# A decoder layer on 8 cores: extra matmuls ahead of two waits in each batch of the cross-attention

## The chip, the cores and the metric

The kernel runs on the 8 cores of one Trainium2 chip. Each core computes 4 of the 32 batch entries, with all weights, and no core talks to another. The time is that of one execution on the device, taken on the slowest core, in microseconds (us). Cores 0 to 3 are one die, 4 to 7 the other.

## The reference

One pre-norm decoder layer in float32: causal self-attention with rotary positions, cross-attention to a context of 361 rows, and a soft mixture of experts. Each part is added to x.

```python
x = x + _L0_attn_ref(_layernorm(x), Wq, Wk, Wv, Wo)                 # (32, 100, 256), 16 heads of 16
x = x + _L0_xattn_ref(_layernorm(x), ctx_1024, ctx_1024, ...)       # keys: (32, 361, 256)
x = x + _L0_ffn_ref(_layernorm(x), ...)                             # 8 experts, 128 slots each, hidden 1024
...
scores = jnp.einsum('bhld,bhsd->bhls', q, k) * SCALE                # the cross-attention
weights = jax.nn.softmax(scores, axis=-1)
out = jnp.einsum('bhls,bhsd->bhld', weights, v)
```

## The kernel before

A core's program has two parts. The first, `attention_and_routing`, does both attentions and the router's logits for its 4 batch entries (called batches 0 to 3 below); the second, `experts`, runs the 8 experts one after the other. The change is in the first.

The first part is a software pipeline that is written out by hand. Each engine (TensorE as `pe`, VectorE as `dve`, ScalarE as `act`, GpSimd as `pool`, SyncE as `sp`, which issues most DMAs) has its own list of stages, each with a lag in steps and a place within a step (tables `sa`, `xa`, `rt`). `stages` sorts each step's entries by place and emits them in that order, so every engine's instructions stand in one fixed order, and engines meet only at semaphores. A step of the pipeline holds different stages of several batches.

The cross-attention of a batch takes two passes over its scores. The first finds each query row's maximum: for each of 16 heads `c_scores(b, h)` (line 745) makes one matmul of 362 columns into one of the two banks `p_s[0]`, `p_s[1]`, and `c_find_max` (line 1054, VectorE) reduces it. `c_transpose_max` (line 743) turns the 16 columns of maxima, `c_make_shift` (line 1060) lays them out as `c_shift`, which lies in the tile `t_sin`, and `place_shift` (line 508, SyncE) copies them by DMA into `qm_hi`, as extra rows of the queries. The second pass makes the scores again, transposed and already shifted: 12 units, `c_scores_t(b, u)` (line 761), two matmuls of 200 columns each into `p_e[0]` or `p_e[1]`, which `c_exponentiate` (line 1280, ScalarE) turns into `eT`; `c_weigh_values` (line 785) multiplies the values by them, in matmuls of 100 columns on 32 columns of the array.

Within a step the first pass of batch b and the second pass of batch b - 1 are interleaved on TensorE, with the self-attention of later batches, the query projection of the next batch, the output projection of the one before and the router's logits. The first of the 16 scores of a batch waits for the maximum of head 14 of the batch before (the bank must be free) and for the queries and keys that SyncE has placed by DMA (`c_place_q`, line 503; `place_k`, line 523). The first of the 12 units waits for the DMA of `place_shift`.

At the very end of the first part the kernel already has matmuls whose result nobody reads: `spare_products` (line 822), 5, 3 and 4 products of 512 columns into `p_o`, in the routing of the last batch.

Of the kernel before, what the change touches and what calls it, by code (L numbers as in the profile page):

```python
# [19 lines left out]
H, DK = 16, 16  # L20
P = 128
# [81 lines left out]
def attention_and_routing(nc, x_dram, ctx_dram, w, consts, p, x, ident, snT_store, xnT_hi, xnT_lo, xn_tokens, first):  # L103


    with ExitStack() as ctx:
# [4 lines left out]
        UNITS = NT * NK  # L111
# [21 lines left out]
        snT_hi, snT_lo = (t[:].rearrange("p (c n) -> p c n", c=DC) for t in snT_store)  # L133
# [88 lines left out]
        def kp(b, j, n=1):  # L222

            return k_halves[b][j // HALF][:, j % HALF:j % HALF + n, :]
# [10 lines left out]
        def qp(b):  # L235

            return qm_hi[:, (B + b) % 3].rearrange("p t a s -> p (t a s)").rearrange("p (j c) -> p j c", j=PAIRS)
# [9 lines left out]
        p_s = [p_s2[:, i, :] for i in range(2)]  # L247
        p_e2 = pb("p_e2", [P, 2, 512])
        p_e = [p_e2[:, i, :] for i in range(2)]
        p_o = pb("p_o", [P, 512])  # L250
# [78 lines left out]
        def on_hi(b, n):  # L329

            return (9 * (in_turn(b) - 1) + n) * 16

        c_s_made = sem("c_s_made")
        c_max_ready = sem("c_max_ready")
# [3 lines left out]
        c_e_ready = sem("c_e_ready")  # L338
# [42 lines left out]
        def in_turn(b):  # L381

            return b // 2 + 1
# [161 lines left out]
        def _(pe):  # L545
            def three_passes(to, pairs):

                for n, (a, b) in enumerate(pairs):
                    mm = pe.matmul(to, a, b, start=n == 0, stop=n == len(pairs) - 1)
                return mm  # L550

            def rows_by_weights(xT_hi, xT_lo, w_hi, w_lo, rows, cols):
                return [(a[:, c, rows], m[:, c, cols]) for c in range(DC)
                        for a, m in ((xT_hi, w_hi), (xT_lo, w_hi), (xT_hi, w_lo))]
# [12 lines left out]
            def project_qk(b):  # L567
                pe.wait_ge(s_xnT_rounded, b + 1)
                pe.wait_ge(s_xnT_left, b + 1)
                if b:  # L570
                    pe.wait_ge(s_v_ready, b)
                for n, (xT, m) in enumerate(rows_by_weights(s_xnT_hi, s_xnT_lo, w_qkv_hi, w_qkv_lo, every, slice(0, 2 * D))):
                    if b == 0 and n % 3 == 0:
                        pe.wait_ge(w_left, W_QK0 + n // 3)
                    mm = pe.matmul(p_q[0:S, 0:2 * D], xT, m, start=n == 0, stop=n == 5)
                mm.then_inc(qk_made, 1)

            def s_project_v(b):
                pe.wait_ge(rot_terms, 3 * b + 3)
                if b == 0:  # L580
                    pe.wait_ge(w_left, W_SV)
                three_passes(p_q[0:S, 0:D], rows_by_weights(s_xnT_hi, s_xnT_lo, w_qkv_hi, w_qkv_lo, every,
                                                            slice(2 * D, 3 * D))).then_inc(s_v_made, 1)
# [82 lines left out]
            def s_project_out(b):  # L666
                pe.wait_ge(s_oT_rounded, b + 1)
                pe.wait_ge(s_oT_left, b + 1)
                if b == 0:
                    pe.wait_ge(w_left, W_O)  # L670
                three_passes(p_t[0:S, 0:D], rows_by_weights(oT_hi, oT_lo, w_o_hi, w_o_lo, every,
                                                            every)).then_inc(s_out_made, 1)
# [70 lines left out]
                pe.transpose(p_x[:, 0:S], c_nmax, ident[0:S, 0:S]).then_inc(c_maxT_made, 1)  # L743

            def c_scores(b, h):
                if h == 0:
                    pe.wait_ge(c_q_hi_placed[b % 2], on_hi(b, 8))
                    pe.wait_ge(c_q_lo_placed[b % 2], 4 * 16 * in_turn(b))
                    if b == 0:
                        pe.wait_ge(filled, PAIRS_FILLED)  # L750
                    pe.wait_ge(c_k_placed, PLACED[b])
                if b == 0 and h == 0:
                    pe.wait_ge(s_max_ready, NT * B)
                    pe.wait_ge(c_v_ready, NK * B)
                if h >= 2 or b:
                    pe.wait_ge(c_max_ready, H * b + h - 1)
                j, i = divmod(h, 2)
                pe.matmul(p_s[h % 2][0:S, 0:SCP], qp(b)[0:3 * KH, j, i * S:(i + 1) * S], kp(b, j)[0:3 * KH, 0, :],  # L758
                          start=True, stop=True).then_inc(c_s_made, 1)

            def c_scores_t(b, u):
                t, n = divmod(u, NK)
                if u == 0:
                    pe.wait_ge(c_q_hi_placed[b % 2], on_hi(b, 9))
                if u >= 2 or b:
                    pe.wait_ge(c_e_ready, UNITS * b + u - 1)
                else:
                    pe.wait_ge(s_e_ready, NT * B)
                keys = slice(KEY0[n], KEY0[n] + KEYS[n])
                for i in range(2):  # L770
                    mm = pe.matmul(p_e[u % 2][0:KEYS[n], 2 * S * i:2 * S * (i + 1)], kp(b, 2 * t + i)[0:SK, 0, keys],  # L771
                                   qp(b)[0:SK, 2 * t + i, :], start=True, stop=True)
                mm.then_inc(c_sT_made, 1)
# [45 lines left out]
                    mm = pe.transpose(p_x[:, i * P:(i + 1) * P], slots[:, e, c * P:(c + 1) * P], ident[:])  # L819
                mm.then_inc(snT_made, 1)  # L820

            def spare_products(n):
                for _ in range(n):
                    pe.matmul(p_o[:], snT_hi[:, 0, 0:P], snT_hi[:, 0, 0:512], start=True, stop=True)

            def transpose_xn(b):
                if b == B - 1:
                    spare_products(5)
                pe.wait_ge(xn_ready, b + 1)
                if b:  # L830
                    pe.wait_ge(firstT_ready, b)
                else:
                    pe.wait_ge(c_q_left, 2 * B)
                    pe.wait_ge(c_q_rounded, 2 * B)
                for c in range(DC):
                    mm = pe.transpose(p_q[:, c * S:(c + 1) * S], xn_tokens[:, b, c * P:(c + 1) * P], ident[0:S, 0:S])
                mm.then_inc(xnT_made, 1)

            def first_logits(b):
                if b == B - 1:  # L840
                    spare_products(3)
                pe.wait_ge(xnT_left, b + 1)
                pe.wait_ge(xnT_rounded, b + 1)
                if b == 0:

                    pe.wait_ge(snT_left, DC)
                    pe.wait_ge(snT_rounded, DC)
                cols = slice(b * S, (b + 1) * S)
                three_passes(p_q[:, AT_L:AT_L + S], [(a[:, c, 0:P], t[:, c, cols]) for c in range(DC) for a, t in (
                    (snT_hi, xnT_hi), (snT_lo, xnT_hi), (snT_hi, xnT_lo))]).then_inc(first_made, 1)  # L850

            def first_transpose(b):
                pe.wait_ge(first_softmax, 3 * b + 3)
                pe.wait_ge(first_exps, 2 * b + 2)
                pe.transpose(p_q[0:S, AT_T:AT_T + P], dispatch[:, b, :], ident[:]).then_inc(firstT_made, 1)
                if b == B - 1:
                    spare_products(4)

            def token_logits(b):

# [14 lines left out]
            for t in range(NT):  # L875
# [5 lines left out]
                          (c_transpose_o, 2, xa["o"]), (c_project_out, 2, xa["out"]), (c_transpose_xn, -1, xa["xn"]),  # L881
                          (project_q, -1, xa["q"]), (c_transpose_q, -1, xa["qT"])]
            cross_part += [(of(c_scores, h), 0, xa[f"mx{h}"]) for h in range(H)]
            cross_part += [(of(c_scores_t, u), 1, xa[f"st{u}"]) for u in range(UNITS)]

            cross_part += [(of(c_weigh_values, u), 2 if u == UNITS - 1 else 1, xa[f"pv{u}"]) for u in range(UNITS)]
            route_part = [(transpose_xn, 0, rt["xn"]), (first_logits, 0, xa["back"] + 0.001), (first_transpose, 0, xa["out"] + 0.001)]

            route_part += [(only(turn, token_logits, b), 0, place) for b, ((turn, place), _) in enumerate(FILLING)]
# [5 lines left out]
        def _(dve):  # L895
# [241 lines left out]
            def find_max(b):  # L1137
# [20 lines left out]
                          (normalise, -1, rt["scale"]), (first_max, 0, xa["back"] + 0.001),  # L1158
                          (invert_first_sum, 0, xa["o"] + 0.002)]
            route_part += [(only(turn, find_max, b), 0, place) for b, (_, (turn, place)) in enumerate(FILLING)]  # L1160
            stages([(0, self_part), (CONTEXT, context_part), (CROSS, cross_part), (ROUTE, route_part)], *STEPS)

# [808 lines left out]
```

## Time and profile before

| | |
|---|---|
| median of 3 runs, lowest, highest | 416.69, 416.56, 416.97 us |
| the profiled execution | 417.98 us; span of its slowest core (core 3) 416.2 us |
| spans of cores 0 to 7 | 412.1, 410.3, 412.0, 416.2, 412.5, 414.3, 415.0, 410.7 us |
| mean granted TensorE clock of cores 0 to 7 | 0.938, 0.942, 0.939, 0.934, 0.939, 0.935, 0.935, 0.949 |
| busy on core 3 | TensorE 90%, VectorE 63%, ScalarE 53%, GpSimd 30% |

The experts begin at 193 us on core 3 and take the rest; there TensorE is busy nearly all the time at a granted clock of 1.0. The cross-attention lies between about 85 and 190 us. "Granted clock" is the share of TensorE's full 2.4 GHz that the chip let it have in a stretch: the records of this kernel show 1.0, and 0.5, which is 1.2 GHz; a value in between is a mean over both. Times in rows are counted from the start of a core's span.

### The profile page before, as it was taken

The page shows a single profiled execution, that of the slowest core. Times are in us where ns is not written, and L with a number is a line of the kernel's source. Part 1 is how long each engine was busy: PE and PEld are TensorE (multiplying, and loading weights), DVE is VectorE, ACT ScalarE, POOL GpSimd, SP SyncE. Part 2 cuts the span into 40 slices and gives each one's busy share as a digit, 9 for nine tenths or more (in the row PEclk, how much of TensorE's full clock was granted, in tenths as well). Part 3 has the DMA queues.
Part 4 walks back from the last instruction along what each step waited for, and adds up shares of the span by engine and source line. Part 5 has one row for each costly group of instructions (what it writes and reads, how often), then busy time and mean ns, then how long its engine had stood idle before and what let it go on. Part 6 is the DMA issues. An engine that isn't in the chain of part 4 may idle for free.

```text
span 416.2 us, 7287 instructions; the slowest of 8 cores (410.3 to 416.2 us)
## 1 busy us (share of the span) xinstructions
PE 374.4 (90%) x2704; PEld 322.7 (78%) x2704; DVE 263.9 (63%) x513; ACT 220.2 (53%) x410; POOL 126.5 (30%) x160
## 2 busy tenths in 40 slices
PE   2676988977879897997999999999999999999995
PEld 1564777855667675766899898998999989989894
DVE  4654566567565756168866668567676686667734
ACT  3442444753344444544764946828559376494750
POOL 8942314275040200001052061340611604206430
PEclk9999999979686858689999999999999999999999
DMA  7857346332530200021503232132122230330001
GB/s 165 244 128 131 99 122 179 76 111 60 122 75 12 64 6 11 2 102 25 190 1 115 101 102 61 55 114 102 26 89 102 101 115 2 115 103 0 2 0 41
DMA packets 17980, 34.04 MB, mean 82 GB/s; under 512 B 8144, under 2 KB 12472, under 8 KB 15768
## 3 DMA queue, kind: packets, MB, share of 16 engines
q1 hardware_dynamic: 17432, 32.74, 27.5%
q0 software_dynamic: 512, 0.82, 0.8%
q8 instruction: 22, 0.36, 0.4%
q14 instruction: 14, 0.11, 0.1%
HBM read 23.63 MB, written 0.41 MB: 58 GB/s over the span
## 4 chain that ended last, share of the span: by engine, by line
PE 51%; DVE 1%; issue 1%
PE ex_p_e L1635 22%; PE ex_p_h L1620 21%; PE ex_p_c L1651 3%; PE ex_p_l L1583 2%; PE ex_p_x L1601 2%; PE ex_p_l L1601 2%; PE ex_p_l L1591 1%; DVE ex_slots_lo L1710 0%; DVE ex_y L1746 0%; PE ex_p_c L1645 0%; DVE x_all L1753 0%; DVE ex_eo L1742 0%; DVE ex_inv L1751 0%; DVE ex_eo L1756 0%; DVE w_store L1733 0%
## 5 line engine op out<-in xcount | busy, mean ns | idle before, releaser
L1620 PE MATMUL ex_p_h<-ex_slots_hi,w_store 128*128 128x512 f32 x256 | 79.7, 392 | 0.0
L1635 PE MATMUL ex_p_e<-ex_w_hi,ex_h_hi 128*128 128x256 f32 x256 | 72.5, 283 | 0.0
L1635 PE MATMUL ex_p_e<-ex_w_hi,ex_h_lo 128*128 128x256 f32 x256 | 71.9, 281 | 0.0
L1635 PE MATMUL ex_p_e<-ex_w_lo,ex_h_hi 128*128 128x256 f32 x256 | 71.9, 281 | 0.0
L1718 DVE TENSOR_TENSOR ex_h_lo<-ex_h,ex_h_hi 128x512 fp32r<-128x512 f32 x64 | 43.3, 697 | 21.6 <-ACT ex_h_hi L1827 21.6
L1620 PEld LDWEIGHTS ex_p_h<-ex_slots_hi,w_store 128*128 128x128 f32 x256 | 47.5, 188 | 9.2
L1826 ACT ACTIVATE ex_h<-ex_p_h,b 128x512 f32<-128x512 f32 x64 | 44.2, 691 | 19.7 <-PE ex_p_h L1620 14.3
L1620 PE MATMUL ex_p_h<-ex_slots_lo,w_store 128*128 128x512 f32 x128 | 49.9, 390 | 0.0
L1635 PEld LDWEIGHTS ex_p_e<-ex_w_hi,ex_h_hi 128*128 128x128 f32 x256 | 48.3, 189 | 0.3
L1635 PEld LDWEIGHTS ex_p_e<-ex_w_hi,ex_h_lo 128*128 128x128 f32 x256 | 48.3, 189 | 0.3
L1635 PEld LDWEIGHTS ex_p_e<-ex_w_lo,ex_h_hi 128*128 128x128 f32 x256 | 48.3, 189 | 0.0
L1827 ACT ACTIVATE ex_h_hi<-ex_p_h,b 128x512 fp32r<-128x512 f32 x64 | 43.6, 682 | 0.0
L1054 DVE TENSOR_REDUCE k_rot<-p_s 100x1 f32<-100x361 f32 x64 | 32.5, 526 | 13.9 <-PE p_s L758 9.3
L1857 POOL CAST ex_combine_hi<-ex_combine 128x400 fp32r<-128x400 f32 x8 | 4.1, 517 | 113.4 <-ACT ex_combine L1811 113.4
L1866 POOL CAST ex_eo_hi<-ex_eo 128x258 fp32r<-128x258 f32 x30 | 27.7, 923 | 26.7 <-DVE ex_eo L1742 26.7
L1280 ACT ACTIVATE eT<-p_e 120x400 f32<-120x400 f32 (+1 forms) x48 | 22.9, 504 | 20.8 <-PE p_e L771 20.4
L1742 DVE TENSOR_TENSOR ex_eo<-ex_p_e,b 128x256 f32<-128x256 f32 x32 | 13.6, 425 | 30.5 <-PE ex_p_e L1635 30.5
L1620 PEld LDWEIGHTS ex_p_h<-ex_slots_lo,w_store 128*128 128x128 f32 x128 | 24.0, 188 | 5.5
L1868 POOL TENSOR_TENSOR ex_eo_lo<-ex_eo,ex_eo_hi 128x258 fp32r<-128x258 f32 x30 | 24.1, 803 | 2.4
L1733 DVE TENSOR_TENSOR w_store<-w_raw,w_store 128x2048 fp32r<-128x2048 f32 x8 | 21.6, 2704 | 0.0
L1826 ACT ACT_TABLE_LOAD x8 | 10.3, 1283 | 17.8 <-PE ex_p_e L1635 17.8
L1817 ACT ACTIVATE ex_slots_hi<-ex_p_x,gamma_col 128x512 fp32r<-128x512 f32 x8 | 5.5, 688 | 26.8 <-PE ex_p_x L1601 26.8
(283 smaller groups left out, 830.7 us busy)
## 6 DMA issues: line engine op xcount, KB each, us to landing
w_raw<-in_ffn_w_dram SPq DMA_DIRECT2D x16, 1024.0 KB, 4.9
qm_hi<-c_q_hi SPq DMA_DIRECT2D x32, 50.0 KB, 2.0
shared<-in_ctx_t_dram SPq DMA_DIRECT2D x4, 362.0 KB, 5.1
k_store<-c_k_hi SPq DMA_DIRECT2D x16, 90.5 KB, 2.1
b<-in_ffn_b_dram SPq DMA_DIRECT2D x8, 128.0 KB, 2.9
w_raw<-in_ffn_slots_dram SPq DMA_DIRECT2D x1, 1024.0 KB, 6.5
qm_hi<-s_q_hi SPq DMA_DIRECT2D x16, 50.0 KB, 2.8
qm_lo<-s_q_lo SPq DMA_DIRECT2D x16, 50.0 KB, 2.2
```

Source lines behind the costliest of these rows:

```text
L1054: dve.tensor_reduce(c_nmax[:, h:h + 1], p_s[h % 2][0:S, 0:SC], X, ALU.max, negate=True).then_inc(c_max_ready, 1)
L1280: act.activation(eT[0:nk, u % ER].rearrange("k h q -> k (h q)"), p_e[u % 2][0:nk, 0:HP * S], ACT.Exp).then_inc(c_e_ready, 1)
L1601: mm = pe.matmul(to[:, b * P:(b + 1) * P], xn_tokens[:, b, c * P:(c + 1) * P], dispatchT[:, b, :], start=True, stop=True)
L1620: mm = pe.matmul(p_h[m % 3][:, 0:R], w[:, c, cols], a[:, c, :], start=n == 0, stop=n == 3 * DC - 1)
L1635: mm = pe.matmul(p_e[b % 2][:, 0:D], a[:, m, rows], w[:, m, :], start=m == 0 and n == 0, stop=m == HC - 1 and n == 2)
L1718: dve.tensor_tensor(h_lo[:, m, :], h[:, (HC * e + m) % 3, :], h_hi[:, m, :].bitcast(F32), ALU.subtract).then_inc(h_split, 1)
L1733: dve.tensor_tensor(first["w1_lo"][:], w1_raw[:].rearrange("p a b -> p (a b)"), first["w1_hi"][:].bitcast(F32), ALU.subtract).then_inc(w1_ ...
L1742: dve.tensor_tensor(eo[:, b, 0:D], p_e[b % 2][:, 0:D], b2[:, e % 2, :], ALU.add).then_inc(e_ready, 1)
L1826: act.activation(h[:, (HC * e + m) % 3, :], p_h[m % 3][:, 0:R], ACT.Gelu, bias=b1[:, e, m:m + 1]).then_inc(h_ready, 1)
L1827: act.activation(h_hi[:, m, :], p_h[m % 3][:, 0:R], ACT.Gelu, bias=b1[:, e, m:m + 1]).then_inc(h_ready, 1)
L1866: pool.tensor_copy(eo_hi[:, b, :], eo[:, b, :]).then_inc(eo_split, 1)
L1868: pool.tensor_tensor(eo_lo[:, b, :], eo[:, b, :], eo_hi[:, b, :].bitcast(F32), ALU.subtract).then_inc(eo_split, 1)
```

## The change

`spare_products` moves up among TensorE's helpers and takes the bank that it writes as an argument. Two calls are added. In front of the first score of batches 1, 2 and 3 come four matmuls of 512 columns into `p_s[0]`, after the wait for that bank and ahead of the waits for the placed queries and keys. In front of the first unit of batches 1, 2 and 3 come four into `p_e[0]`, again after the wait for the bank and ahead of the wait for the shift. Both added waits are ones that follow anyway a line or two later. Each bank is then written over by the score or unit for which it was meant. That makes 24 matmuls and 24 weight loads more for a core. The operand `snT_hi` is read from whatever stands there (early on, weights of the self-attention).

```diff
+            def spare_products(to, n):
+                for _ in range(n):
+                    pe.matmul(to[:], snT_hi[:, 0, 0:P], snT_hi[:, 0, 0:512], start=True, stop=True)
...
             def c_scores(b, h):
+                if h == 0 and b:
+                    pe.wait_ge(c_max_ready, H * b - 1)
+                    spare_products(p_s[0], 4)
                 if h == 0:
                     pe.wait_ge(c_q_hi_placed[b % 2], on_hi(b, 8))
                     pe.wait_ge(c_q_lo_placed[b % 2], 4 * 16 * in_turn(b))
...
             def c_scores_t(b, u):
                 t, n = divmod(u, NK)
+                if u == 0 and b:
+                    pe.wait_ge(c_e_ready, UNITS * b - 1)
+                    spare_products(p_e[0], 4)
                 if u == 0:
                     pe.wait_ge(c_q_hi_placed[b % 2], on_hi(b, 9))
...
-            def spare_products(n):
-                for _ in range(n):
-                    pe.matmul(p_o[:], snT_hi[:, 0, 0:P], snT_hi[:, 0, 0:512], start=True, stop=True)
-
             def transpose_xn(b):
                 if b == B - 1:
-                    spare_products(5)
+                    spare_products(p_o, 5)
```

(The calls with 3 and 4 products get the argument `p_o` in the same way.)

TensorE around the first score of batch 3. Before (`p_o<-eT` are weighings of values, `p_s` scores for the maximum, `p_q<-ident,xn_tokens` a transpose for the router, `p_x<-ident,k_rot` the transpose of the maxima):

```order
L758 MATMUL p_s<-k_store,qm_hi 100x362
L785 MATMUL p_o<-eT,c_v 32x100 x12
L758 MATMUL p_s<-qm_lo,qm_hi 100x362
L836 MATMUL p_q<-ident,xn_tokens 128x100 x2
L743 MATMUL p_x<-ident,k_rot 128x100
L758 MATMUL p_s<-qm_lo,qm_hi 100x362
```

And now:

```order
L765 MATMUL p_s<-k_store,qm_hi 100x362
L795 MATMUL p_o<-eT,c_v 32x100 x12
L554 MATMUL p_s<-snT_hi 128x512 x4
L765 MATMUL p_s<-qm_lo,qm_hi 100x362
L842 MATMUL p_q<-ident,xn_tokens 128x100 x2
L747 MATMUL p_x<-ident,k_rot 128x100
L765 MATMUL p_s<-qm_lo,qm_hi 100x362
```

The four products of line 554 stand ahead of the first score, and so also ahead of the transpose of the maxima of the batch before. It is the same at batches 1 and 2.

TensorE around the first unit of batch 2 (`p_e`), before (`p_t<-ident,o` belongs to the output projection of the batch before):

```order
L758 MATMUL p_s<-qm_lo,qm_hi 100x362 x2
L802 MATMUL p_t<-ident,o 128x100 x2
L758 MATMUL p_s<-qm_lo,qm_hi 100x362
L771 MATMUL p_e<-qm_hi,k_store 121x200 x2
L758 MATMUL p_s<-qm_lo,qm_hi 100x362
L771 MATMUL p_e<-qm_hi,k_store 120x200 x2
```

And now:

```order
L765 MATMUL p_s<-qm_lo,qm_hi 100x362 x2
L812 MATMUL p_t<-ident,o 128x100 x2
L765 MATMUL p_s<-qm_lo,qm_hi 100x362
L554 MATMUL p_e<-snT_hi 128x512 x4
L781 MATMUL p_e<-qm_hi,k_store 121x200 x2
L765 MATMUL p_s<-qm_lo,qm_hi 100x362
L781 MATMUL p_e<-qm_hi,k_store 120x200 x2
```

The four products stand between the fifth score of batch 3 and the first unit of batch 2. Nothing else moves on any engine.

## Rows read from the trace of the kernel before

**Rows 1.** The cores: span, and mean granted clock.

```profile
core 1: 410.3 us, clock 0.942
core 3: 416.2 us, clock 0.934
```

**Rows 2.** Stretches of core 3: us, then busy us (xinstructions) by engine, PEclk, DMA, GB/s.

```profile
121.90:132.20 10.30, 8.74 (x47) 7.21 (x48) 5.20 (x14) 2.17 (x5) 1.60 (x2) 0.50 0.07 10
142.40:146.70 4.30, 4.30 (x20) 3.31 (x18) 3.47 (x10) 0.83 (x4) 0.00 (x0) 0.50 0.17 24
146.70:156.10 9.40, 9.40 (x76) 7.51 (x75) 4.53 (x11) 4.09 (x11) 0.00 (x0) 0.50 0.01 2
162.90:173.20 10.30, 9.24 (x65) 7.67 (x66) 2.28 (x9) 3.63 (x10) 0.00 (x0) 0.50 0.08 12
```

**Rows 3.** TensorE's timeline, core 3: start, us, instruction [idle time before, releaser].

```profile
102.65 0.41 PE L758 MATMUL p_s<-k_store,qm_hi 96*100 96x362 f32 x1 [0.80 <-DMA qm_hi<-c_q_hi]
...
122.80 0.62 PE L758 MATMUL p_s<-k_store,qm_hi 96*100 96x362 f32 x1 [1.90 <-DMA qm_hi<-c_q_hi]
...
127.33 0.73 PE L771 MATMUL p_e<-qm_hi,k_store 112*121 112x200 f32 x2 [0.67 <-DMA qm_hi<-t_sin]
...
141.96 0.38 PE L758 MATMUL p_s<-qm_lo,qm_hi 96*100 96x362 f32 x1 [0.56 <-DVE k_rot L1054]
...
146.68 0.73 PE L771 MATMUL p_e<-qm_hi,k_store 112*121 112x200 f32 x2
...
161.94 0.39 PE L836 MATMUL p_q<-ident,xn_tokens 100*128 100x100 f32 x2
...
166.46 1.13 PE L771 MATMUL p_e<-qm_hi,qm_lo 112*121 112x200 f32 x4 [0.87 <-DMA qm_hi<-t_sin]
...
178.45 0.39 PE L836 MATMUL p_q<-ident,xn_tokens 100*128 100x100 f32 x2
```

**Rows 4.** TensorE's timeline, core 3: blocks of 512 columns at either clock.

```profile
181.08 2.01 PE L86 MATMUL p_s<-snT_hi,route_store 128*100 128x512 f32 x4
182.89 0.41 PE L549 MATMUL p_t<-xw_o_hi,oT_hi 128*100 128x256 f32 x1
...
184.87 1.08 PE L86 MATMUL p_s<-snT_hi,route_store 128*100 128x512 f32 x4
185.79 1.31 PE L824 MATMUL p_o<-snT_hi 128*128 128x512 f32 x5
```

**Rows 5.** A stretch of core 1 in the step from batch 2's first score.

```profile
124.10:127.40 3.30, 3.30 (x29) 2.83 (x27) 1.26 (x3) 1.10 (x3) 0.00 (x0) 0.50 0.00 0
```

**Rows 6.** TensorE's timeline, core 1: batch 2's first score, batch 1's first unit, batch 3's first score.

```profile
119.04 0.41 PE L758 MATMUL p_s<-k_store,qm_hi 96*100 96x362 f32 x1
...
123.29 0.46 PE L771 MATMUL p_e<-qm_hi,k_store 112*121 112x200 f32 x2 [0.89 <-DMA qm_hi<-t_sin]
...
137.27 0.38 PE L758 MATMUL p_s<-qm_lo,qm_hi 96*100 96x362 f32 x1 [0.56 <-DVE k_rot L1054]
```

**Rows 7.** A stretch of core 7 in the last step of units.

```profile
157.10:170.70 13.60, 12.04 (x95) 9.75 (x98) 4.26 (x15) 5.40 (x16) 0.00 (x0) 0.50 0.06 9
```

**Rows 8.** TensorE's timeline, core 7: the ends of that step.

```profile
156.73 0.39 PE L836 MATMUL p_q<-ident,xn_tokens 100*128 100x100 f32 x2
...
174.15 0.39 PE L836 MATMUL p_q<-ident,xn_tokens 100*128 100x100 f32 x2
```

**Rows 9.** Timeline of core 3, SyncE's DMA issues and one VectorE instruction.

```profile
104.08 0.63 SPq L508 DMA_DIRECT2D qm_hi<-t_sin  x1
...
114.43 4.88 SPq L503 DMA_DIRECT2D qm_hi<-c_q_hi  x8
...
143.49 0.34 DVE L1060 TENSOR_TENSOR t_sin<-p_x,kinds 16x200 fp32r<-16x200 f32 x1
...
143.85 0.63 SPq L508 DMA_DIRECT2D qm_hi<-t_sin  x1
```

**Rows 10.** ScalarE's largest group in core 3's stretch 146.7 to 156.1: busy, mean ns | idle before.

```profile
L1280 ACT ACTIVATE eT<-p_e 120x400 f32<-120x400 f32 (+1 forms) x7 | 3.5, 505 | 4.0 <-PE p_e L771 4.0
```

More of the change, by code:

```diff
@@ L840, in first_logits @@
                 if b == B - 1:
-                    spare_products(3)
+                    spare_products(p_o, 3)
                 pe.wait_ge(xnT_left, b + 1)
@@ L856, in first_transpose @@
                 if b == B - 1:
-                    spare_products(4)
+                    spare_products(p_o, 4)
             def token_logits(b):
```

## The prediction

> **What bounds the kernel now.** I read the cores first [rows 1]: the slowest core has the lower mean clock, so TensorE's clock is worth following. The table of stretches [rows 2] then shows where it falls in the cross-attention: on core 3 it is at 0.50, that is 1.2 GHz, from 121.9 to 132.2, from 142.4 to 156.1 and from 162.9 to 173.2. The reader is to see that TensorE's busy time fills two of these stretches: 4.30 of 4.30 us and 9.40 of 9.40 us, while VectorE has 4.53 and ScalarE 4.09 in the second. ScalarE idles 4.0 us there, for TensorE's units [rows 10]. So in these stretches TensorE at half speed is the bound. Next I looked at what TensorE did at the places of the change [rows 3]. At the first score of batches 1, 2 and 3 (102.65, 122.80, 141.96) it had waited 0.80, 1.90 and 0.56 us; at the first unit of batches 1, 2 and 3 (127.33, 146.68, 166.46) 0.67, nothing and 0.87 us. Each fall comes near one of these thin places.
>
> I call the time from the first score of batch 1 to that of batch 2 step 1 (20.15 us), on to batch 3 step 2 (19.16), on to the router's transpose at 161.94 step 3 (19.98), and on to the next at 178.45 step 4 (16.51) [rows 3].
>
> **What the change costs.** Nothing is removed and no DMA is added. A block of four products of 512 columns takes 0.92 us at 2.4 GHz (from 184.87 to the next instruction at 185.79) and 1.81 us at 1.2 GHz (from 181.08 to 182.89) [rows 4]. Placed after the wait for its bank and ahead of the others, a block is hidden as far as TensorE waits there anyway [rows 3]:
>
> - Batch 1's first score: 0.92 against 0.80, so +0.1.
> - Batch 2's first score: the 1.90 us for the query DMA cover it at either clock, 0.
> - Batch 1's first unit: core 1, which gets there at 2.4 GHz, waits 0.89 us for the shift [rows 6], which covers 0.92 nearly: +0.1 (ends 0 and 1.81 - 0.67 = 1.1).
> - Batch 3's first score: the wait of 0.56 us is for VectorE's maximum, for which the block waits too. Nothing covers it: +0.9. Behind it stand the transpose of the maxima, then VectorE's shift (143.49) and SyncE's issue of it (143.85) [rows 9], so batch 2's first unit is late as well, by the same 0.9, not once more.
> - Batch 2's first unit: no wait now, since TensorE gets there late at 1.2 GHz. At 2.4 GHz it gets there earlier and meets the shift's DMA; I take +0.3 (ends 0 and 1.8), nearer the first, as at batch 1's on core 1.
> - Batch 3's first unit: the clock fell at 162.9, before it; 1.81 less the wait of 0.87 gives +0.9.
>
> Sum of the costs: 2.3 us.
>
> **What it gives.** That the blocks keep the clock up is the supposition of the forecast. They put full 128 by 128 products into the places after which it falls. The block that the kernel already has, five such products at 185.79, stands in a stretch at the upper level [rows 4].
>
> - Step 1: SyncE issues from 104.08 on (the shift, then keys, then at 114.43 eight placings of queries until 119.31) [rows 9], and batch 2's first score waits for the last of these. TensorE's speed is not in that chain: 0. Ends: a gain of 1.9, if the whole wait closes, and a loss of 0.1.
> - Step 2: core 1 had 3.3 us at 1.2 GHz in it [rows 5], core 3 9.4 (from 122.80 to 132.2) [rows 2, 3]; core 1 took 18.23 us [rows 6] against 19.16. That is 0.93 us for 6.1, or 0.15 each. By this the whole would give 1.4. But the 3.3 us left to core 1 are those in which TensorE is busy throughout. The upper end is half of the 4.9 us from the first unit to 132.2, plus the 0.28 us by which core 1's first unit comes earlier after the first score (4.25 against 4.53): 2.7. I take 2.4, nearer the upper, since the dense part is what is left.
> - Step 3: the 9.40 us after the first unit are all TensorE's [rows 2]. At twice the speed they would give 4.7, and VectorE with 4.53 us would then just fit. The lower end is 0.15 for each of 13.7 us, 2.1. I take 3.8, because ScalarE idles for TensorE there and has room [rows 10].
> - Step 4: the fall stays, but a full block stands at the first unit, and the clock can come back before 173.2, at the earliest after the block, near 168. Core 7 had 13.6 us at 1.2 GHz there [rows 7] and took 17.42 us [rows 8], core 3 10.3 and 16.51: 0.91 for 3.3, or 0.28 each. Five us earlier give 1.4; ends 0 and 2.5. I take 1.2.
>
> Sum of the gains: 7.4. Net: 7.4 - 2.3 = 5.1 us. The profiled execution took 417.98 us, 1.3 above the median of 416.69; the same sum set against it gives 412.9, and against the median **411.6**. The experts, from 193 us on, only begin earlier.
>
> **A rule against it.** At the first score of batch 3 TensorE had waited 0.56 us only, and the clock fell at 142.4 all the same [rows 2, 3]. The Trainium skill (TensorE: Matmul & The Clock Gate, Why this matters for your kernels) puts a fall down to idle gaps between bursts of matmuls. By that rule alone a block helps where it fills a long wait, and only the 1.90 us at batch 2 are one; it would leave step 3 as it is. The row at 141.96 speaks against idleness as the only cause, so my sum counts step 3.
>
> **Rivals.**
>
> 1. *Kept for half of it* (16%). A batch's two blocks are 4 to 5 us apart (122.80 and 127.33, 141.96 and 146.68 [rows 3]), and between them stand thin instructions with waits. The clock could fall in between and come back after the second block, at other times on each core, as the cores' falls differ now [rows 2, 5, 7]. For it: core 1 was at 1.0 at its first unit and fell behind it [rows 5, 6]. Half the gains of steps 2 and 3 and those of step 4, 3.1 + 1.2, less the costs of 2.3 and 0.5 for a block at 1.2 GHz: 1.5 us faster, 415.2.
> 2. *Idleness decides* (6%). The clock stays up in step 2 and falls at 142.4 as now. Gain 2.4; costs 0.1 + 0.1 + 0.9 + 1.8 (the first unit of batch 2 with no wait to hide in) + 0.9 = 3.8: 1.4 slower, 418.1. The skill's rule above is this case.
> 3. *The blocks are paid and buy nothing* (7%). The clock is at 0.50 at all three first units in spite of the blocks ahead. Then each is paid at 1.81 us less its wait: 1.1 + 1.8 + 0.9, with 0.1 + 0.9 at the first scores: 4.8 slower, 421.5. It decides from the point where the granted clock is 0.50 when the first units begin. Against it: the densest stretches now raise the clock again (132.2, 156.1), so it does answer to work.
> 4. *Nothing left of it* (5%). The clock stays up and other engines take up the time: SyncE's chain in step 1, VectorE with 4.53 us and the shift's DMA in step 3, so that the gain is no more than the costs, 416.7. Against it: ScalarE's idle time [rows 10].
>
> **How the numbers follow.** The forecast has 66%. Within 0.2% (0.8 us) is about what a measurement of this kernel can tell from no change. Faster: forecast and rival 1, 82%. Same: rival 4, 5%. Slower: rivals 2 and 3, 13%. The forecast's own range: at the good end the upper ends of steps 2 to 4, 2.7 + 4.7 + 2.5, less 2.3, with half of step 1's 1.9, make 8.6 us, so 408.1; at the other the lower ends, 1.4 + 2.1 + 0, less 2.3, give 415.5. That already takes in rival 1, so the range is 408.0 to 415.5 and leaves out rivals 2 to 4, 18%.
>
> **What would show it.** In the changed kernel's profile the granted clock should be 1.0 from batch 2's first score to step 3's end on most cores, save for short falls; step 2 should take about 17 us and step 3 about 17 with the block at its start counted in; step 1 stays near 20; in step 4 a fall remains but is shorter. The wait of 1.90 us should be filled. I am wrong in the size if the units after the first do not speed up though the clock is at 1.0, and wrong in the cause if the first units of batches 1 and 2 still begin at 0.50.

## The result and the profile after

The changed kernel takes 411.06 us (median of 5 executions, 409.22 to 412.56) against 416.86 for the kernel before on the same chip (median of 5): a ratio of 0.9856, with a 95% interval of 0.9825 to 0.9888. The forecast was 411.6, its range 408.0 to 415.5. The ratios below leave out disturbed executions, among them two of e5's four (446 and 452 us) and one of e2's four (415.33 us): e2 stands at 0.981 without it, and its median of all four, 410.26, is 0.984 of the 416.73 before on that chip.

The cores of the profiled execution, which took 411.06 us; the columns are those of [rows 1]. The slowest core is now core 4.

```profile
core 3: 405.8 us, clock 0.973
core 4: 409.3 us, clock 0.966
```

Core 3 gained more than the others. Part of this isn't the change's: in the profile before, it alone had a low clock in its routing too. So the steps of the prediction are compared as means over the eight cores, read from each core's TensorE timeline at the prediction's instructions:

| kernel | ratio (95% interval) | step 1 | step 2 | step 3 | step 4 | sum |
|---|---|---|---|---|---|---|
| before | | 19.53 | 18.92 | 19.98 | 16.61 | 75.04 |
| the change | 0.9856 (0.9825 to 0.9888) | 19.02 | 17.94 | 16.29 | 16.69 | 69.94 |
| e9, the change again | 0.9837 (0.9806 to 0.9868) | 19.41 | 18.18 | 16.42 | 15.16 | 69.17 |
| e1, at first scores only | 1.0046 (1.0019 to 1.0074) | 20.12 | 20.50 | 19.45 | 16.69 | 76.76 |
| e2, at first units only | 0.981 (0.9755 to 0.9866) | 19.45 | 18.00 | 16.19 | 14.47 | 68.11 |
| e10, the same again | 0.984 (0.9794 to 0.9887) | 19.36 | 17.78 | 16.19 | 14.46 | 67.79 |
| e3, 32 columns of weights | 0.9851 (0.9799 to 0.9902) | 18.95 | 18.13 | 16.29 | 16.10 | 69.47 |
| e4, without the last block | 0.9876 (0.9836 to 0.9916) | 19.55 | 18.09 | 16.22 | 16.68 | 70.54 |
| e5, that block at step 4's start | 0.9898 (0.9875 to 0.9922) | 19.07 | 18.05 | 16.40 | 17.14 | 70.66 |
| e6, both | 0.9855 (0.9822 to 0.9887) | 20.05 | 18.08 | 16.33 | 15.09 | 69.55 |
| e7, units and step 4's start | 0.9847 (0.9823 to 0.9871) | 19.22 | 17.82 | 16.19 | 15.01 | 68.24 |
| e8, two products at units only | 0.9977 (0.9962 to 0.9991) | 19.87 | 18.43 | 18.38 | 15.78 | 72.46 |
| e11, behind the wait | 1.0019 (0.9998 to 1.0041) | 20.07 | 19.84 | 17.69 | 17.91 | 75.51 |
| e12, ahead of the seventh unit | 1.0037 (1.0013 to 1.0061) | 20.05 | 19.65 | 20.56 | 17.93 | 78.19 |

Steps are in us, from one profiled execution of each kernel; each ratio is to the kernel before on the same chip, from several executions. The gain of the change, 5.1 us of the four steps, lies mostly in step 3 (3.7) and step 2 (1.0). The experts take 223.1 us in both.

Stretches of core 3 after, with the columns of [rows 2]:

```profile
119.60:137.80 18.20, 16.36 (x181) 12.17 (x174) 12.89 (x36) 8.67 (x21) 5.23 (x10) 1.00 0.19 43
137.80:141.20 3.40, 3.40 (x15) 2.70 (x13) 1.38 (x4) 0.33 (x1) 0.00 (x0) 0.50 0.00 0
141.20:155.30 14.10, 12.89 (x157) 9.54 (x156) 10.30 (x31) 7.36 (x20) 0.00 (x0) 1.00 0.06 8
155.30:169.40 14.10, 11.74 (x150) 8.41 (x150) 6.15 (x21) 8.12 (x22) 0.00 (x0) 1.00 0.15 33
```

From 119.6 us on, the three times at which the clock was low in [rows 2] are down to one, of 3.4 us. VectorE, busy 10.30 of 14.10 us in step 3, isn't the bound yet. TensorE's timeline on core 3 after, with the columns of [rows 3], shows where the time went:

```profile
119.65 1.20 PE L554 MATMUL p_s<-snT_hi 128*128 128x512 f32 x4
120.69 0.33 PE L765 MATMUL p_s<-k_store,qm_hi 96*100 96x362 f32 x1
...
124.86 0.46 PE L781 MATMUL p_e<-qm_hi,k_store 112*121 112x200 f32 x2
...
137.27 1.65 PE L554 MATMUL p_s<-snT_hi 128*128 128x512 f32 x4 [0.47 <-DVE k_rot L1060]
138.71 0.51 PE L765 MATMUL p_s<-qm_lo,qm_hi 96*100 96x362 f32 x1
...
143.81 0.39 PE L781 MATMUL p_e<-qm_hi,k_store 112*121 112x200 f32 x2
...
155.26 0.39 PE L842 MATMUL p_q<-ident,xn_tokens 100*128 100x100 f32 x2
...
159.70 0.67 PE L781 MATMUL p_e<-qm_hi,qm_lo 112*121 112x200 f32 x4 [0.63 <-DMA qm_hi<-t_sin]
...
169.40 0.39 PE L842 MATMUL p_q<-ident,xn_tokens 100*128 100x100 f32 x2
```

Line 554 is the blocks. Batch 2's first score (120.69) no longer shows the wait of 1.90 us [rows 3]: the block stands in it. From batch 2's first unit to the router's transpose it is 143.81 to 155.26, 11.45 us against 15.26 before (146.68 to 161.94 [rows 3]): 3.8 less. Batch 3's block waits for VectorE's maximum as foretold and ran into the one low stretch: 1.44 us from 137.27 to the score at 138.71.

ScalarE's largest group on core 3, from 143.8 to 155.2; it answers to [rows 10]:

```profile
L1286 ACT ACTIVATE eT<-p_e 120x400 f32<-120x400 f32 (+1 forms) x12 | 5.6, 504 | 3.3 <-PE p_e L781 3.3
```

The 12 exponentials waited 3.3 us for TensorE, 0.28 each, where 7 had waited 4.0, 0.57 each.

Step 4 is another matter. Core 4 after, the stretch and then TensorE's timeline:

```profile
155.80:169.40 13.60, 13.33 (x98) 10.99 (x98) 3.83 (x14) 4.92 (x14) 0.00 (x0) 0.50 0.06 9
```

```profile
155.00 0.39 PE L842 MATMUL p_q<-ident,xn_tokens 100*128 100x100 f32 x2
...
158.39 2.06 PE L554 MATMUL p_e<-snT_hi 128*128 128x512 f32 x4
160.24 0.98 PE L781 MATMUL p_e<-qm_hi,qm_lo 112*121 112x200 f32 x4
...
172.91 0.39 PE L842 MATMUL p_q<-ident,xn_tokens 100*128 100x100 f32 x2
```

The clock fell ahead of the block, which was paid at 1.2 GHz, and the step took 17.91 us; core 3, without a fall, took 14.14. Cores 0, 2, 4 and 7 went like core 4 (17.89 to 17.94), core 5 like core 3 (14.19), cores 1 and 6 fell near 161 (16.72 and 16.80).

### The profile page after: what moved, and what is told of

Same layout as the page of the kernel before. It is cut to its first block, busy times and chain, and to the rows that moved or that the text cites. A ratio compares the mean times of both kernels' runs of the same rounds, so it can differ in the third digit from the quotient of the medians.

```text
span 409.3 us, 7335 instructions; the slowest of 8 cores (405.8 to 409.3 us)
## 1 busy us (share of the span) xinstructions
PE 370.7 (91%) x2728; PEld 318.4 (78%) x2728; DVE 263.4 (64%) x513; ACT 219.7 (54%) x410; POOL 126.7 (31%) x160
## 4 chain that ended last, share of the span: by engine, by line
PE 52%; DVE 1%; issue 1%
PE ex_p_e L1641 22%; PE ex_p_h L1626 22%; PE ex_p_c L1657 3%; PE ex_p_l L1589 2%; PE ex_p_x L1607 2%; PE ex_p_l L1607 2%; PE ex_p_l L1597 1%; DVE ex_slots_lo L1716 0%; DVE ex_y L1752 0%; PE ex_p_c L1651 0%; DVE x_all L1759 0%; DVE ex_eo L1748 0%; DVE ex_inv L1757 0%; DVE ex_eo L1762 0%; DVE w_store L1739 0%
## 5 line engine op out<-in xcount | busy, mean ns | idle before, releaser
L1748 DVE TENSOR_TENSOR ex_eo<-ex_p_e,b 128x256 f32<-128x256 f32 x32 | 13.6, 425 | 30.5 <-PE ex_p_e L1641 30.5
L1832 ACT ACT_TABLE_LOAD x8 | 10.3, 1283 | 17.8 <-PE ex_p_e L1641 17.8
```

The source lines that it names most:

```text
L1748: dve.tensor_tensor(eo[:, b, 0:D], p_e[b % 2][:, 0:D], b2[:, e % 2, :], ALU.add).then_inc(e_ready, 1)
L1832: act.activation(h[:, (HC * e + m) % 3, :], p_h[m % 3][:, 0:R], ACT.Gelu, bias=b1[:, e, m:m + 1]).then_inc(h_ready, 1)
```

## The experiments

All edits are to the changed kernel.

**Which block carries the gain.** e1 keeps only the blocks ahead of the first scores, e2 only those ahead of the first units.

```diff
 # e1_scores_only
-                if u == 0 and b:
-                    pe.wait_ge(c_e_ready, UNITS * b - 1)
-                    spare_products(p_e[0], 4)
 # e2_units_only
-                if h == 0 and b:
-                    pe.wait_ge(c_max_ready, H * b - 1)
-                    spare_products(p_s[0], 4)
```

> Only the three blocks ahead of the first scores stay; those ahead of the first units are out. If a block keeps the clock up by the work that it gives the array (theory), the falls near the first scores of batches 2 and 3 go, but the clock can fall later, between the first score and the first unit, on some cores: step 2 near 18.3 us and step 3 16 to 18 us in the mean of the cores, step 4 at 16.5 as before the change, the kernel 412 to 414 us. If the blocks at the first units carry the gain, step 3 stays near 20 us and the kernel at 416 to 418 us.

> Only the three blocks ahead of the first units stay. Theory: the falls near the first scores of batches 2 and 3 are back, the first units begin at 0.50 or just after a fall, a block there takes 1.8 us, and the clock comes back earlier than in the kernel before on some cores: step 2 18 to 19 us, step 3 18 to 20 us, step 4 as with the change (14 to 18 us by core), the kernel 413 to 417 us. If the blocks at the first scores are only cost (rival), it is as fast as the change or faster, 410 to 411 us.

e1 is slower than the kernel before, 1.0046. Its step 2 took 24.31 us on core 1 and 24.45 on core 3. Core 3 of e1, the stretch, and TensorE's timeline:

```profile
123.10:143.60 20.50, 20.11 (x153) 16.08 (x154) 10.02 (x27) 8.18 (x18) 2.78 (x5) 0.50 0.11 31
```

```profile
118.12 1.19 PE L554 MATMUL p_s<-snT_hi 128*128 128x512 f32 x4
...
123.50 0.73 PE L778 MATMUL p_e<-qm_hi,k_store 112*121 112x200 f32 x2 [0.89 <-DMA qm_hi<-t_sin]
```

The block at 118.12 ran at 2.4 GHz and held the clock through batch 2's first score. It fell at 123.1 instead, in the wait ahead of batch 1's first unit (0.89 us), and stayed at 0.50 for 20.5 us, in which TensorE was busy for 20.11. On these two cores a block at a first score alone put the fall off into the dense stretch, and step 2 became 5 to 6 us longer than before (18.23 and 19.16 us). The slowest core of this execution is another, core 7: its step 1 took 23.71 us, with the clock at 0.50 for 17 us from 105.5.

e2 keeps the gain. Core 3 of e2, first three stretches and then TensorE's timeline:

```profile
120.70:127.50 6.80, 6.08 (x22) 5.00 (x23) 3.69 (x10) 0.75 (x3) 1.70 (x2) 0.50 0.11 15
127.50:141.40 13.90, 12.08 (x158) 9.36 (x157) 10.28 (x29) 7.84 (x19) 2.78 (x5) 1.00 0.18 45
141.40:157.00 15.60, 13.82 (x163) 10.10 (x163) 11.73 (x34) 8.08 (x22) 0.00 (x0) 1.00 0.05 8
```

```profile
121.42 0.62 PE L762 MATMUL p_s<-k_store,qm_hi 96*100 96x362 f32 x1 [1.64 <-DMA qm_hi<-c_q_hi]
...
125.09 1.91 PE L554 MATMUL p_e<-snT_hi 128*128 128x512 f32 x4
126.80 0.57 PE L778 MATMUL p_e<-qm_hi,k_store 112*121 112x200 f32 x2
...
139.53 0.38 PE L762 MATMUL p_s<-qm_lo,qm_hi 96*100 96x362 f32 x1 [0.56 <-DVE k_rot L1057]
...
158.36 1.17 PE L554 MATMUL p_e<-snT_hi 128*128 128x512 f32 x4
160.17 0.67 PE L778 MATMUL p_e<-qm_hi,qm_lo 112*121 112x200 f32 x4 [0.64 <-DMA qm_hi<-t_sin]
```

The wait at batch 2's first score is back (1.64 us) and the clock falls there as before, but the block at 125.09 stands in front of the first unit, and the clock returns at 127.5. In the kernel before it returned at 132.2, though both fell within 1.3 us of each other. Then batch 3's first score waits 0.56 us at 139.53, as much as before [rows 3], and the clock does not fall behind it. So that wait alone was not what made the clock fall at 142.4. The block of batch 2 comes after this place and the block of batch 1 some 14 us ahead of it: by the order in time it would be the earlier one that removed this fall. No run took out batch 2's block alone, so this last step is argued, not tested.

**What in a block matters.** e3 leaves all six blocks and makes their weights 32 columns wide in place of 128. e8 has blocks only at the first units, of two products in place of four.

```diff
 # e3_narrow
+            def narrow_products(to, n):
+                for _ in range(n):
+                    pe.matmul(to[0:32], snT_hi[:, 0, 0:32], snT_hi[:, 0, 0:512], start=True, stop=True)
...
-                    spare_products(p_s[0], 4)
+                    narrow_products(p_s[0], 4)
...
-                    spare_products(p_e[0], 4)
+                    narrow_products(p_e[0], 4)
 # e8_units_two, with e2's edit
-                    spare_products(p_e[0], 4)
+                    spare_products(p_e[0], 2)
```

> The same six blocks at the same places, with the same 512 columns each and so the same time on TensorE, but the weights are 32 columns wide in place of 128. Theory (the array's work counts): the clock falls in steps 2 and 3 as before the change, the blocks are paid and buy nothing or little: steps 2 and 3 near 20 us each, the kernel 416 to 421 us. Rival (it is enough that TensorE doesn't idle): the clock is as with the wide blocks, 410 to 412 us.

> Blocks ahead of the three first units alone, of two products in place of four. If the length of the block decides (theory now), the clock comes back later at batch 1's first unit and falls on some cores in step 3 or 4: steps 2 and 3 18 to 20 and 17 to 19 us, the kernel 412 to 416 us. If any filling of the wait is enough (rival), it is as with four, with a little less to pay: 409.5 to 411 us.

TensorE's timeline on core 3 of e3, two of the blocks:

```profile
117.55 1.11 PE L558 MATMUL p_s<-snT_hi 128*32 128x512 f32 x4
121.62 1.08 PE L558 MATMUL p_e<-snT_hi 128*32 128x512 f32 x4
```

They use a quarter of the array's columns for the same time, and the ratio, 0.9851, and steps 1 to 3 are those of the change within 0.2 us. e8 gives nearly all of the gain back by time, 0.9977, and 4.4 of some 7 us by the sum of the steps: 72.46 against e2's 68.11 and 75.04 before. Core 0 of e8, with a block at 144.55 inside it:

```profile
140.50:154.20 13.70, 13.70 (x87) 10.93 (x89) 7.71 (x20) 4.79 (x13) 0.00 (x0) 0.50 0.06 9
```

Of the two, the length of a block decided here, and the width of its weights did not. A shorter block could fail only because it leaves more of the wait idle, as it does in step 4 (1.11 us on core 3 of e8, 0.64 on core 3 of e2). Step 2 shows that this is not all. Core 0 of e8, a stretch and then the timeline:

```profile
120.00:130.30 10.30, 9.50 (x50) 7.85 (x51) 5.32 (x14) 2.16 (x5) 1.65 (x2) 0.50 0.07 10
```

```profile
124.47 1.05 PE L554 MATMUL p_e<-snT_hi 128*128 128x512 f32 x2
125.33 0.71 PE L778 MATMUL p_e<-qm_hi,k_store 112*121 112x200 f32 x2
```

At 1.2 GHz the two products left no idle time ahead of batch 1's first unit, and the clock was still low for 10.3 us, as long as in the kernel before [rows 2]. It was the same on cores 2, 4 and 6; on core 5 the clock came back after 6.8 us, as on core 3 of e2. So in step 2 a filled wait alone is not enough.

**Filled wait, or just more work.** e11 moves the three blocks of the units behind the wait for the shift, so that the wait stays idle and the same products follow it. e12 puts them ahead of the seventh unit. Neither has blocks at first scores. e9 is the change again and e10 is e2 again, on the same chip.

```diff
 # e11_units_behind (e12_unit_six: u == 6), after the waits of the unit, with e1's and e2's edits
+                if u == 0 and b:
+                    spare_products(p_e[0], 4)
                 keys = slice(KEY0[n], KEY0[n] + KEYS[n])
```

> Blocks only at the first units, but behind the wait for the shift: the wait stays idle, and the same four products follow it. Theory (what counts is that the wait is filled): the clock falls as in the kernel before, steps 2 and 3 near 19 and 20 with 0.9 to 1.8 for the block on top, 418 to 422. Rival (what counts is more work close to this place, filled wait or not): the clock stays up in step 3, step 3 16.5 to 17.5, 411 to 413, which is the former kernel's time less its gain plus about 0.6 for each of three waits that are no longer used.

> The same three blocks ahead of the seventh unit of batches 1 to 3, where TensorE does not wait for a DMA. Theory (the place between the first score and the first unit is what matters): the fall stays, each block is paid at 0.9 to 1.8 us, steps 2 and 3 20 to 21, 419 to 422. Rival (more products anywhere in a step hold the clock, or bring it back): step 3 below 18, 411 to 414.

> The changed kernel once more, on the same chip as the next three. Both theories: 410.5 to 412, steps 2 and 3 near 17.9 and 16.3, step 4 between 14 and 18 from core to core. It is there to be set beside the next one.

> The blocks ahead of the first units alone, once more. Theory (the blocks ahead of the first scores give nothing beside those ahead of the units, and bring on the fall in step 4): 409 to 410.5, at least 0.8 below the changed kernel on this chip, step 4 near 14.5 on most cores. Rival (the earlier difference was chance, each set of cores falls where it happens to): 410.5 to 412, the two within 0.5 of each other, step 4 with 17 to 18 on two cores or more.

The same 12 products give 0.984 in the wait (e10), 1.0019 behind it (e11) and 1.0037 six units on (e12). Core 3 of e11, stretches and timeline:

```profile
120.90:131.20 10.30, 8.62 (x32) 7.16 (x32) 4.54 (x12) 1.66 (x4) 1.83 (x2) 0.50 0.07 10
141.00:157.00 16.00, 13.71 (x162) 10.17 (x151) 10.92 (x30) 7.04 (x20) 0.00 (x0) 1.00 0.05 7
```

```profile
126.45 2.07 PE L554 MATMUL p_e<-snT_hi 128*128 128x512 f32 x4 [0.67 <-DMA qm_hi<-t_sin]
128.32 0.57 PE L777 MATMUL p_e<-qm_hi,k_store 112*121 112x200 f32 x2
...
163.59 1.20 PE L554 MATMUL p_e<-snT_hi 128*128 128x512 f32 x4 [1.59 <-DMA qm_hi<-t_sin]
```

In step 2 the clock is low for 10.3 us as in the kernel before [rows 2], and the block is paid on top: 19.84 on the mean. In step 4 the wait of 1.59 us stands, and the clock falls on all eight cores, on six of them behind it (the step took 17.91 on the mean); in e10 and e2 the block fills it but for 0.64 us, and seven cores of eight keep the clock. In step 3, however, six cores of e11 kept the clock up (17.11 to 17.15) and two did not (19.37 and 19.40): there, the theory's "clock falls as before" failed, and the rival's number came. So in steps 2 and 4 four products pay only inside the wait, and by e8 two inside it are too few on four cores in step 2; in step 3 work right behind the wait does much of the same (17.69 against 19.98 before). e12 has a low stretch in step 3 on all cores, and step 3 is longer than before, 20.56; core 0:

```profile
140.10:153.70 13.60, 13.31 (x77) 10.71 (x78) 7.79 (x21) 4.42 (x12) 0.00 (x0) 0.50 0.06 9
```

e10 came out with 0.984 and e9 with 0.9837: by time, the blocks at the first scores can't be told from nothing when those at the units are there. Step 4 was near 14.1 on seven cores of e10, as in e2, and between 14.13 and 17.03 in e9, but the times of both overlap. The falls of step 4 do differ: in the profiles with all six blocks (the change, e9, e3) 16 of 24 cores have one, with the unit blocks alone (e2, e10) 2 of 16. So the blocks at the first scores go with falls in step 4; no run shows how.

**Step 4.** e4 leaves out the block of batch 3's first unit. e5 puts four products at the start of step 4 in its place, ahead of the transpose of batch 3's maxima. e6 has that block beside all six, e7 beside those at the units.

```diff
 # e4_no_last, e5_last_step
-                if u == 0 and b:
+                if u == 0 and 0 < b < B - 1:
 # e5_last_step, e6_both, e7_units_last (e7 with e2's edit)
             def c_transpose_max(b):
+                if b == B - 1:
+                    pe.wait_ge(c_max_ready, H * B - 1)
+                    spare_products(p_s[0], 4)
```

> The change without the block ahead of batch 3's first unit. Theory: steps 1 to 3 as with the change (about 19.0, 17.9, 16.3 us in the mean); in step 4 the block costs 0.8 us where the clock has fallen before it and doesn't bring it back earlier, so the slowest cores win 0.8 us or more: step 4 16.5 to 17.2 us in the mean, the kernel 409.5 to 410.5 us. Rival: the block shortens the falls of step 4 on some cores, and without it step 4 is never near 14 us and the kernel the same or slower, 411 to 412 us.

> The change without the block ahead of batch 3's first unit, and with one of four products into the free score bank ahead of the transpose of batch 3's maxima, at the start of step 4. Theory: step 4 took 14.1 us on the cores on which the clock stayed at 1.0 and 16.5 to 17.9 on the others, so if a block ahead of the fall holds it, step 4 is 14 to 15 us on all cores and the kernel 407 to 409 us. Rival, from the run with first-score blocks alone: a block at a first score only puts the fall off into the dense stretch, where the clock can stay at 0.50 for long, and only a block at the first unit helps: step 4 16.5 to 18 us and the kernel 411 to 413 us.

> The change with the block at the start of step 4 as well, and the one ahead of batch 3's first unit kept. If both places together hold the clock, step 4 is 14 to 15 us on all cores and the kernel 407.5 to 409 us; if the start of step 4 makes no difference, step 4 is 14 to 18 us by core and the kernel 410.5 to 412.5 us.

> Blocks ahead of the three first units, and the one at the start of step 4, none ahead of the first scores. If step 4 is at 14.1 us on all cores with the unit blocks alone (7 of 8 cores in the run with these alone), the new block is paid with 0.3 us and buys nothing: 405.5 to 407 us in the span of the slowest core, the kernel 409.5 to 411 us. If the one core that fell in step 4 there (16.8 us) is the rule in other executions, the block takes it away and the kernel is at 407.5 to 409 us.

Without the last block no core came under 16.45 us in step 4; with it, cores came down to 14.13. So it pays where the clock holds. At the step's start instead (e5), it brought nothing: every core has a low stretch from about 160 or later on, and the step took 17.14. Both together (e6) held step 4 at 14.67 or 14.68 on six cores, 0.54 above the cores without a fall in e2, which is what no wait hides of the block at the start. But in e6 step 1 took 22.74 and 22.76 us on cores 2 and 6, whose clock stayed at 0.50 for 13.6 us from 106.4. e7 is level with e6 and the change in time. None of these is shown to be faster than the change.

## Why the prediction came out as it did

The time and the sign came out, and step 3's term; the cause that the forecast supposed held in part only, and step 4's term failed. That the four steps gave the forecast's 5.1 us so closely is in part luck: steps 1 and 3 gave 0.5 and 0.2 more than their terms, steps 2 and 4 each 0.4 less, and these cancel.

- **Step 3** was to give 3.8 less 0.3 for the block, 3.5 net. It gave 3.7 on the mean. On core 3 the part behind the first unit gave 3.8, and the part ahead of it, where the block stands, took 5.10 us against 4.72: a cost of 0.4.
- **Step 2** was to give 2.4, less 0.1 for batch 1's first unit and 0.9 for batch 3's first score: 1.4. It gave 1.0. On core 3 the step became 1.14 us shorter with 1.44 us spent on that block, so the gain was 2.6, and the cost was the larger one because the clock was at 0.50 for part of the block.
- **Step 1** was put at 0, within ends of a loss of 0.1 and a gain of 1.9. It gave 0.5 in this profile and 0.1 in e9's, in which one core took 22.76. The wait of 1.90 us is filled.
- **Step 4** was put at 1.2 less 0.9. This term failed. It has no one size: the same program took from 14.14 to 17.94 us on the cores of one execution, 16.69 on the mean, and 15.16 in the next one profiled (e9). The forecast took the fall to stay and to be cut short by the block. That is one outcome of several: on cores 1 and 6 the fall lasted 6.8 us, on cores 3 and 5 there was none, and on the other four it was longer than core 3's before (13.6 against 10.3 us). With the clock up, core 3 gained 2.4, since the block hid in the wait for the shift and cost nothing, where the forecast's upper end was 2.5 less 0.9; with a fall ahead of the block, core 4 lost 1.4, where its lower end was 0 less 0.9.
- **The cause: "They put full 128 by 128 products into the places after which it falls."** By e3 the full width of the first half is not needed: a quarter of the columns does the same. By e8 the length of the block is a size that counts. The second half fails for the first scores: alone (e1) the blocks there cost 1.9 us of the 416.73 that the kernel before took on that chip (0.0046 of it). The forecast credited six blocks alike where three carry the gain, and paid 0.9 for one without which the time is no longer (e2, e10).
- **"The row at 141.96 speaks against idleness as the only cause."** The row was read as if a fall belonged to the wait just ahead of it. e2 has the same wait of 0.56 us with no fall behind it. e10, e11 and e12 show that in steps 2 and 4 the same products help only in the wait; e8's step 2 shows that a filled wait is not enough, and e11's step 3 that work behind a wait counts as well. So idleness decides more than the forecast allowed, and not alone; what exactly makes the clock fall or return stays open. The Trainium skill (TensorE: Matmul & The Clock Gate, A second HAM failure mode: psum-queue depth-cycling) describes a kernel whose clock swings because TensorE idles briefly and often between groups of matmuls. The rows agree: the waits at these places are of 0.56 to 1.90 us, one or two to a step [rows 3].

Rival 2, by which step 3 would have stayed as it was and the time been 418.1, did not come; rival 1's mechanism, a fall between a batch's two blocks, did come in 3.4 us pieces on four cores (core 3, 137.8 to 141.2): steps 2 and 3 took together 0.9 us more on cores 1, 3 and 5 than on the four without such a piece, and step 2 1.4 more on core 6. Against rival 3: batch 1's and 2's first units began at 1.0 on all cores but core 6, where batch 1's began at 0.50.

Open remain: whether the change without the blocks at the first scores is faster than the change (0.981 and 0.984 against 0.9856 and 0.9837, with intervals that overlap); why in seven profiles, with blocks at the first scores or without (e1, e4, e6, e9; e8, e11, e12), one or two cores spent 13.6 to 20.5 us around step 1 at 0.50 (an execution of the kernel before, of 420.11 us and without a profile, has one core some 4 us behind the rest too); and which of two unit blocks removes the fall of step 3.

## What to carry to other kernels

Where the profile shows TensorE at half clock in a stretch in which it is busy throughout, look at the short waits in the thin part ahead of it, and fill them with products nobody reads, placed behind the wait for their bank and ahead of the one for the data; in this kernel the same products behind that wait or elsewhere brought no gain in time (1.0019 and 1.0037). Then read the granted clock on every core: here blocks that were too short (e8) gave most of the gain back, and blocks at the wrong one of two waits (e1) moved the fall instead of removing it, into dense work where it cost more than the one it replaced. Cost such a change from the part of the step that runs at half speed, and give it a range as wide as the cores differ.

## What the runs showed that was not expected

Dense work does not always bring the clock back. On core 3 of e1 it stayed at 0.50 for 20.5 us with TensorE busy for 20.11 of them, where the kernel before got it back after 13.7 us of work without a gap (142.4 to 156.1 [rows 2]). The forecast had used the latter against rival 3.

The cores of one execution, with one program, differ by up to 3.8 us in one step of some 16: step 4 has the clock at 0.50 for 13.6 us on core 4 and not at all on core 3. The Trainium skill (TensorE: Matmul & The Clock Gate, What's actually happening) says that the chip's watch on activity runs free of the program, so that the same kernel changes clock at other places from run to run; the rows agree, with 14.14 to 17.94 us for step 4 in one execution and 14.13 to 17.03 in the next one profiled (e9).
